# Restacking the split parts of q and k by SBUF-to-SBUF transfers, one per slot, in place of a scatter to DRAM and a gather back

**Profiler page.** How to read it: one execution, slowest core, us unless ns; L and a number is a source line. 1 busy time by engine, 2 the same in 40 slices (tenths; PEclk the granted TensorE clock), 3 DMA queues, 4 the chain that set the end, 5 groups by cost and what they waited for, 6 DMA issues and landing times. The chain is left out here.

```text
span 151.5 us, 2686 instructions
## 1 busy us (share of the span) xinstructions
PE 121.4 (80%) x910; PEld 79.8 (53%) x910; DVE 111.4 (74%) x281; ACT 83.0 (55%) x146; POOL 66.5 (44%) x63
## 2 busy tenths in 40 slices
PE   0453864569999976994988997999889999999981
PEld 0232442446666644862774664756456757666561
DVE  4589369999788899259589989689998445564562
ACT  3267457664589987770562463783238363443440
POOL 7004311498114996290030390627337636355420
PEclk9999999555799999697799999999999999999999
DMA  3956987699800070000000000000000000020002
GB/s 109 280 217 238 275 228 215 202 295 217 224 8 4 11 218 4 2 0 4 2 0 0 0 0 0 4 0 2 0 2 0 0 6 0 0 69 0 0 0 69
DMA packets 11085, 11.01 MB, mean 73 GB/s; under 512 B 880, under 2 KB 9456, under 8 KB 11072
## 3 DMA queue, kind: packets, MB, share of 16 engines
q1 hardware_dynamic: 9984, 7.87, 18.3%
q0 software_dynamic: 384, 1.67, 3.7%
q10 hardware_dynamic: 704, 1.31, 2.8%
HBM read 7.11 MB, written 3.67 MB: 71 GB/s over the span
## 5 line engine op out<-in xcount | busy, mean ns | idle before, releaser
L415 POOL TENSOR_TENSOR hlo<-QS,hhi 128x512 fp32r<-128x512 f32 (+1 forms) x24 | 31.3, 1307 | 43.8 <-ACT hhi L572 43.8
L880 DVE TENSOR_TENSOR KS<-silu,ps 128x512 f32<-128x512 f32 x24 | 16.5, 686 | 14.9 <-ACT silu L562 14.7
L562 ACT ACTIVATE silu<-ps 128x512 f32<-128x512 f32 (+1 forms) x26 | 15.4, 592 | 17.2 <-PE ps L1010 17.2
L572 ACT ACTIVATE hhi<-QS 128x512 fp32r<-128x512 f32 (+1 forms) x26 | 16.3, 627 | 13.7 <-DVE QS L897 13.7
L1010 PE MATMUL ps<-x2hi,w13hi 128*128 128x512 f32 (+1 forms) x52 | 22.0, 423 | 1.1 <-DVE KS L880 1.0
L1010 PE MATMUL ps<-x2hi,w13lo 128*128 128x512 f32 (+1 forms) x52 | 20.8, 400 | 0.0
L1010 PE MATMUL ps<-x2lo,w13hi 128*128 128x512 f32 (+1 forms) x52 | 20.7, 398 | 0.0
L762 DVE TENSOR_REDUCE negmax<-ps 128x8 f32<-128x1024 f32 x16 | 18.9, 1213 | 0.9 <-PE ps L1010 0.9
L520 ACT ACTIVATE PT<-ps 128x1024 f32<-128x1024 f32 x16 | 16.3, 1017 | 2.8 <-PE ps L1010 2.6
L897 DVE TENSOR_TENSOR QS<-KS,ps 128x512 f32<-128x512 f32 x24 | 16.2, 681 | 0.1
L1010 PEld LDWEIGHTS ps<-x2hi,w13hi 128*128 128x128 f32 (+1 forms) x52 | 9.8, 189 | 5.0 <-DVE KS L880 2.4
(11 more groups left out here) (146 smaller groups left out, 218.2 us busy)
## 6 DMA issues: line engine op xcount, KB each, us to landing
scr_k<-kpart SPq DMA_DIRECT2D x4, 384.0 KB, 3.5
scr_q<-qpart SPq DMA_DIRECT2D x4, 384.0 KB, 2.9
KS<-scr_k SPq DMA_DIRECT2D x8, 192.0 KB, 3.5
QS<-scr_q SPq DMA_DIRECT2D x8, 192.0 KB, 4.1
w_stage<-in_w13T ACTq DMA_DIRECT2D x1, 816.0 KB, 5.6
w_stage<-in_w13T POOLq DMA_DIRECT2D x1, 816.0 KB, 6.3
w_stage<-in_w2T POOLq DMA_DIRECT2D x1, 768.0 KB, 5.7
x_sb<-in_x SPq DMA_DIRECT2D x1, 384.0 KB, 6.1
```

Source lines behind the costliest of these rows:

```text
L415: pool.tensor_tensor(hlo[0:n, s % HBUF, :], hact[0:n, s % HBUF, :], hhi[0:n, s % HBUF, :].bitcast(F32), ALU.subtract).then_inc(hlo_done, 1)
L562: act.activation(silu[0:n, s % 2, :], ps[0:n, GB[s % 2], :], ACT.Silu).then_inc(silu_done, 1)
L572: act.activation(hhi[0:n, s % HBUF, :], hact[0:n, s % HBUF, :], ACT.Copy).then_inc(hhi_done, 1)
L880: dve.tensor_tensor(su[:, s % 4, :], silu[:, s % 2, :], ps[:, UB[s % 2], :], ALU.mult).then_inc(u_read, 1)
```

**Starting point.**

| what | value |
|---|---|
| time, median of 2 runs | 154.29 us (154.08 to 154.5) |
| profiled execution | 153.25 us, span 151.5 us |
| PE busy | 121.4 us (80%) |
| DVE busy | 111.4 us (74%) |
| ACT busy | 83.0 us (55%) |
| POOL busy | 66.5 us (44%) |
| HBM read, written | 7.11 MB, 3.67 MB |

**Task.**

```python
def proj(x, W, bias):                       # b=8, s=128, d=128, H=16 heads, DK=8
    return (x @ W.T + bias).reshape(b, s, H, DK).transpose(0, 2, 1, 3)
q = proj(layernorm(x), Wq, bq); k = proj(ctx, Wk, bk); v = proj(ctx, Wv, bv)
attn = softmax(einsum('bhqd,bhkd->bhqk', q, k) / sqrt(DK))
x = x + tanh(g_xattn) * (einsum('bhqk,bhkd->bhqd', attn, v) merged @ Wo.T + bo)
x = x + tanh(g_ffn) * ffn(layernorm(x))     # routed top-4 of 16 experts, and a shared one
```

**Modification.** The feature order of Wq, Wk, bq and bk is permuted on the host, so that a projected row p belongs to head pair p mod 8. Each slot of a stack is then filled by one transfer from SBUF to SBUF (128 partitions, one row of tokens each) into every eighth row of `QS` or `KS`; the scratch tensors are gone. A part is written once, and the transfers repeat it: 6 transfers for each of 6 chunk tensors (256, 256 and 512 tokens, for k and q), issued as the parts come ready. The stacks now have 64 rows for a head, of which slots 6 and 7 hold the maxima and ones for the maxima's rows; unused rows of `QS` are zeroed, so there are four new fills of `QS` (one on DVE, one on POOL, two on ACT). The maxima of a batch go by one transfer, not two. The layer norm of batches 2 to 7, before one group, is now two (2 to 3, 4 to 7), the second around `split(2)`. Batches 4 to 7 of q and k are split as one chunk of 512 tokens, so `split(6)` and `split(7)` are gone.

```diff
-KROWS = NS * DK
-MROWS = KROWS + MPARTS
+HROWS = 8 * DK
+MROW = NS
+        def set_keys(eng, quarter):
+            eng.memset(stack_quarter(KS, quarter), ONES2).then_inc(stack_set["k"][min(quarter, 2)], 1)
+        def set_queries(eng, quarter):
+            eng.memset(stack_quarter(QS, quarter), 0.0).then_inc(stack_set["q"][min(quarter, 2)], 1)
...
-        def gather(eng, n):
...
-            for ph in range(2):
-                src = scr[t][c][HP * DK * ph:HP * DK * (ph + 1), :]
-                rows = slice(64 * ph, 64 * ph + KROWS)
-                eng.dma_start({"q": QS, "k": KS}[t][c // 2][rows, :, cols],
-                              src.rearrange("(h d) (s t) -> (d s) h t", d=DK, s=NS)
-                              ).then_inc(stacked[t][c], 16)
+        def restack(eng, n, part_no):
             t, c = PROJ[n]
+            h, at = divmod(CHUNKS[c].start, HT)
+            cols = slice(at, at + CHUNKS[c].stop - CHUNKS[c].start)
+            for slot in range(NS):
+                if SLOTS[t][slot] == part_no:
+                    eng.dma_start({"q": QS, "k": KS}[t][h][slot:128:HROWS // DK, :, cols],
+                                  part[t][c][:, part_no, :]).then_inc(stacked[t][c], 16)
...
-                sp.dma_start(scr[t][c], part[t][:, c % 2, :, :].rearrange("p s t -> p (s t)"))\
-                    .then_inc(scr_out[t][c], 16)
+            def restack_all(n):
                 t, c = PROJ[n]
+                sp.wait_ge(stack_set[t][c], 2 if c == 2 else 1)
+                sp.wait_ge(proj_moved, n + 1)
+                restack(sp, n, 0)
+                sp.wait_ge(mid_ready, n + 1)
+                restack(sp, n, 1)
+                sp.wait_ge(low_ready, n + 1)
+                restack(sp, n, 2)
+            for n in range(SPLIT_BY_DVE):
+                restack_all(n)
             for b in range(B):
                 h, ts = tok(b)
                 sp.wait_ge(mt_copied, b + 1)
-                for ph in range(2):
-                    n = MPARTS * HP
-                    sp.dma_start(QS[h][64 * ph + KROWS:64 * ph + MROWS, :, ts],
-                                 mT_sb[n * ph:n * ph + n, b % 2, :]).then_inc(m_in[b % 2], 16)
+                sp.dma_start(QS[h][MROW:128:HROWS // MPARTS, :, ts],
+                             mT_sb[:, b % 2, :]).then_inc(m_in[b % 2], 16)
+                if b < 2:
+                    restack_all(SPLIT_BY_DVE + b)
...
+            act.wait_ge(zero_set, 1)
+            set_queries_by_copy(2)
+            set_queries_by_copy(3)
+            guess_rstd(0, LN_GROUPS[0])
             act.wait_ge(kp_in, 16)
             first_part(0)
-            copy_first_part(0)
             move_xnT(0)
-            guess_rstd(1, slice(QB, B))
+            guess_rstd(1, LN_GROUPS[1])
             first_part(1)
+            act.dma_start(w_stage[:, 0:NE * NI + NI], w13T[:, 0, :]).then_inc(w1_in, 16)
             first_part(2)
-            copy_first_part(1)
+            move_xnT(1)
+            guess_rstd(2, LN_GROUPS[2])
             act.preload_act_table_set("exp_and_others")
+            first_part(3)
+            first_part(4)
+            second_part(4)
+            move_xnT(2)
...
             dve.wait_ge(x0_in, 16)
-            ln_all_stats(slice(0, QB))
-            ln_refine(0, slice(0, QB))
-            ln_apply(x_sb, slice(0, QB))
-            dve.wait_ge(x1_in, 16)
-            ln_all_stats(slice(QB, B))
+            ln_all_stats(LN_GROUPS[0])
+            ln_refine(0, LN_GROUPS[0])
+            ln_apply(x_sb, LN_GROUPS[0])
             dve.wait_ge(kp_in, 16)
             split(0)
+            dve.wait_ge(x1_in, 16)
+            ln_all_stats(LN_GROUPS[1])
             split(1)
-            ln_refine(1, slice(QB, B), ln_ready)
-            ln_apply(x_sb, slice(QB, 2 * QB))
+            ln_refine(1, LN_GROUPS[1])
+            ln_apply(x_sb, LN_GROUPS[1])
+            ln_all_stats(LN_GROUPS[2])
             split(2)
+            ln_refine(2, LN_GROUPS[2], ln_ready)
             split(3)
             split(4)
...
-                if i == 1:
-                    split(6)
...
-                if i == 1:
-                    split(7)
```

More of the change, by code:

```diff
@@ L98, in flamingo @@
         identF, identB = sb("identF", [128, 128]), sb("identB", [128, 128], BF16)
-        rest = sb("rest", [128, 2, QT])
-        part = {"q": sb("qpart", [128, 2, NS, QT], BF16), "k": sb("kpart", [128, 2, NS, QT], BF16)}
+        rest_near, rest_far = sb("rest_near", [128, 4, QT]), sb("rest_far", [128, 2, HT])
+        part = {t: [sb(f"{t}part{c}", [128, 3, CHUNKS[c].stop - CHUNKS[c].start], BF16)
+                    for c in range(NC)] for t in "qk"}
+        zero = sb("zero", [128, 1])
         QS = [sb(f"QS{h}", [128, HP, HT], BF16) for h in range(NHALF)]
@@ L146, in flamingo @@
         o_sb = xb_sb
-        scr = {t: [nc.dram_tensor(f"scr_{t}{c}", [H * DK, NS * QT], BF16, kind="Internal").ap()
-                   for c in range(NQ)] for t in "qk"}
         ps = stack.enter_context(nc.psum_tensor("ps", [128, 8, 512], F32))
@@ L156, in flamingo @@
         ident_ready, bident_ready, consts = sem("ident_ready"), sem("bident_ready"), sem("consts")
-        vpad_ready, stack_set = sem("vpad_ready"), [sem(f"stack_set{c}") for c in range(NQ)]
+        vpad_ready, zero_set = sem("vpad_ready"), sem("zero_set")
+        stack_set = {t: [sem(f"{t}_stack_set{c}") for c in range(NC)] for t in "qk"}
         xb_ready, sel_ready, wsplit = sem("xb_ready"), sem("sel_ready"), sem("wsplit")
@@ L161, in flamingo @@
         kproj, qproj, vproj = sem("kproj"), sem("qproj"), sem("vproj")
-        proj_moved, rest_ready, slots_ready = sem("proj_moved"), sem("rest_ready"), sem("slots_ready")
+        proj_moved, rest_ready = sem("proj_moved"), sem("rest_ready")
         whi_ready = sem("whi_ready")
-        first_copied, mid_ready, low_ready = sem("first_copied"), sem("mid_ready"), sem("low_ready")
+        mid_ready, low_ready = sem("mid_ready"), sem("low_ready")
         ln_ready, xn_rest_ready = sem("ln_ready"), sem("xn_rest_ready")
-        scr_out = {t: [sem(f"scr_out_{t}{c}") for c in range(NQ)] for t in "qk"}
-        stacked = {t: [sem(f"stacked_{t}{c}") for c in range(NQ)] for t in "qk"}
+        stacked = {t: [sem(f"stacked_{t}{c}") for c in range(NC)] for t in "qk"}
         var_ready, rstd_guess = sem("var_ready"), sem("rstd_guess")
@@ L202, in bank, with stack_quarter @@
             return ps[:, n, 0:cols]
-        def set_stacks(eng, c):
-            cols = slice(QT * (c % 2) // 2, QT * (c % 2) // 2 + QT // 2)
-            eng.memset(KS[c // 2][:, :, :].bitcast(F32)[:, :, cols], ONES2).then_inc(stack_set[c], 1)
+        def stack_quarter(stacks, quarter):
+            cols = slice(QT * (quarter % 2) // 2, QT * (quarter % 2) // 2 + QT // 2)
+            return stacks[quarter // 2][:, :, :].bitcast(F32)[:, :, cols]
+        def set_keys(eng, quarter):
+            eng.memset(stack_quarter(KS, quarter), ONES2).then_inc(stack_set["k"][min(quarter, 2)], 1)
+        def set_queries(eng, quarter):
+            eng.memset(stack_quarter(QS, quarter), 0.0).then_inc(stack_set["q"][min(quarter, 2)], 1)
         def w13_half(n):
@@ L233, in wait_u_read, with rest @@
                 eng.wait_ge(h_done, s + 1)
-        PROJ = [(t, c) for c in range(NQ) for t in "kq"]
+        PROJ = [(t, c) for c in range(NC) for t in "kq"]
         PROJ_BANK = {("k", 0): 0, ("q", 0): 1, ("k", 1): 4, ("q", 1): 5, ("k", 2): 3, ("q", 2): 4}
-        MID, LOW = {"q": (3, 4), "k": (1, 4)}, {"q": 5, "k": 2}
         def proj_ps(t, c):
-            cols = slice(QT * (c == 3), QT * (c == 3) + QT)
-            return ps[:, PROJ_BANK[t, min(c, 2)], cols]
-        def gather(eng, n):
+            return bank(PROJ_BANK[t, c], CHUNKS[c].stop - CHUNKS[c].start)
+        def rest(n):
+            return rest_near[:, n, :] if n < SPLIT_BY_DVE else rest_far[:, n - SPLIT_BY_DVE, :]
+        def restack(eng, n, part_no):
             t, c = PROJ[n]
[L251 to L254, removed]
-            for ph in range(2):
-                src = scr[t][c][HP * DK * ph:HP * DK * (ph + 1), :]
-                rows = slice(64 * ph, 64 * ph + KROWS)
-                eng.dma_start({"q": QS, "k": KS}[t][c // 2][rows, :, cols],
-                              src.rearrange("(h d) (s t) -> (d s) h t", d=DK, s=NS)
-                              ).then_inc(stacked[t][c], 16)
+            h, at = divmod(CHUNKS[c].start, HT)
[4 more added lines that the diff above has]
+                                  part[t][c][:, part_no, :]).then_inc(stacked[t][c], 16)
         def send_out(eng, n):
@@ L274, in _ @@
             sp.dma_start(ctx1_sb[:, :], ctxT1).then_inc(ctx1_in, 16)
-            def spread(n):
+            def restack_all(n):
                 t, c = PROJ[n]
[L279 to L283, removed]
-                sp.dma_start(scr[t][c], part[t][:, c % 2, :, :].rearrange("p s t -> p (s t)"))\
-                    .then_inc(scr_out[t][c], 16)
[L287 to L296, removed]
```

(95 more changed lines are left out.)

**Predicted.** The change was taken to act on what stands ahead of attention, with later stages only shifted. 154.3 + 0.3 (start of attention) - 1.2 (first batches) = 153.4 us, range 150.3 to 155.9.

**After the run.**

| | before | after |
|---|---|---|
| time, median | 153.9 us | 157.66 us |
| profiled execution, span | 153.25 us, 151.5 us | 158.05 us, 156.3 us |
| PE busy | 121.4 us | 123.5 us |
| DVE busy | 111.4 us | 111.2 us |
| ACT busy | 83.0 us | 79.5 us |

What follows compares the result with a forecast made beforehand.

Steps and rivals of the forecast that it cites:

- The wait for the first q stack goes, but a later release of POOL's normalizations takes its place, so that attention starts where it did.: Start of attention: 1.95 us wait removed, POOL's release 3.6 us later, first scores near 20.7 us, plus 0.3 us.
- A transfer takes half a microsecond to issue.: First q chunk: six transfers issued from about 11 to 13.5 us, half a microsecond each, landed near 16 us.
- The first batches gain 1.2 us.: First batches: fewer DVE splits, no ACT slot copies, small maxima operations stretched beside POOL's run; minus 1.2 us.
- The later stages take the shift as it is.: Later attention and expert stages: untouched, so they carry the earlier shift with no further gain or loss.
- its rival: 36 transfers on one queue delay batches 4 to 7; attention stalls 2 us, 155.9 us; slower by over 2% given 0.07.
- The cost of a stall is its length: Attention, in the rival case: delayed stacks and maxima transfers stall it by 2 us, for 155.9 us.

**Why the prediction was wrong.**

The main cause of the slowdown: the last transfers of the last q chunk run into the 816 KB load of w3, a weight of the experts that POOL fetches. They are issued last on one queue, from 31.85 to 35.63 us, the load starts at 33.48 us, and those issued behind its start take 6.0 us to land in place of 2.4. PE stands still for 4.38 us before the scores of batch 4. With the load held back until they had landed, and nothing changed in the order of SyncE's queue, they landed in 2.4 us, the stall was gone, and the kernel took 153.89 us in place of 157.66 (four executions, the slowest 154.93). With the last k chunk issued 3 us earlier, so that the q chunk was out before the load, it took 153.02 us.

The forecast was 153.4 us, in a range up to 155.9; measured were 157.66 us, ratio 1.024 (1.0197 to 1.0282). Step by step:

- *The wait for the first q stack goes, but a later release of POOL's normalizations takes its place, so that attention starts where it did.* Held. The release came 3.1 us later (forecast 3.6) and the first scores at 20.13 us (forecast 20.7, before 20.45). With the last k chunk issued early and the layer norm back in one group POOL was released at 13.1 us and the scores began at 18.23 us.
- *A transfer takes half a microsecond to issue.* Too low: 0.63 us each in the last q chunk, and the six of the first q chunk went out from 11.57 to 15.82 us, where 11 to 13.5 was forecast. That did no harm at the start. But 30 of the 36 transfers, and the maxima between them, keep SyncE's queue occupied nearly without a break from 11.6 to 36.3 us, except for 2.4 us in which it waits for the maxima of batch 0 while the k chunk has been ready since 20.8 us.
- *The first batches gain 1.2 us.* Held: the maxima of batch 3 start 1.19 us earlier (33.72 and 34.91 us). Of this 0.73 us is the small operation on the maxima beside POOL's run, 0.89 us in place of 1.62. In the traces of the two kernels that differ from the kernel after in the load of w3 alone, the gain was 1.01 and 0.77 us.
- *The later stages take the shift as it is.* This step failed. The prediction counted no wait behind batch 3, though SyncE's order was in the diff, and put a stall there only as its rival, at 2 us (which on top of 153.4 gives 155.4 us, not the 155.9 it names). It was 4.38 us. The mechanism of the rival, many transfers on one queue, was only half of it: the queue alone, with the load out of the way, costs no stall. What was not counted is a transfer on another queue, POOL's, that starts in the middle of the issues and multiplies their landing time by 2.5.
- *The cost of a stall is its length* (so the rival counted it). It was more. The scores of batch 4 are 3.1 us late (1.2 us gained, 4.4 lost), but batch 5 is 4.75 us late. The windows of the kernel after (us; busy us of PE, PEld, DVE, ACT, POOL with counts; granted clock; DMA share; GB/s) show why:

```profile
39.00:40.00 1.00, 0.00 (x0) 0.00 (x0) 0.00 (x0) 0.00 (x0) 0.00 (x0) 1.00 0.77 150
40.00:41.00 1.00, 0.00 (x0) 0.01 (x1) 0.00 (x0) 0.00 (x0) 0.00 (x0) 0.76 0.07 12
41.00:44.00 3.00, 2.85 (x24) 1.73 (x26) 1.26 (x3) 0.00 (x0) 0.00 (x0) 0.50 0.00 0
44.00:47.00 3.00, 3.00 (x43) 2.20 (x42) 1.56 (x2) 1.94 (x4) 0.00 (x0) 0.50 0.03 8
47.00:48.00 1.00, 1.00 (x19) 0.80 (x19) 0.75 (x4) 0.47 (x2) 0.00 (x0) 0.83 0.00 0
```

After some 4 us without a matmul the granted clock is at 0.50, the 1.2 GHz level, just as PE takes up work again, and stays there until after 47 us, with PE busy nearly all the time. The kernel before had a stretch at 0.50 as well, and a longer one, but it had ended by 40 us:

```profile
30.00:37.00 7.00, 5.24 (x75) 4.07 (x77) 6.93 (x6) 4.32 (x6) 6.47 (x9) 0.50 0.95 249
41.00:48.00 7.00, 6.65 (x138) 4.86 (x134) 5.99 (x15) 6.50 (x12) 1.92 (x1) 1.00 0.04 9
```

The distance from the maxima of batch 4 to those of batch 5 follows the clock in all seven profiled kernels. It is 4.08 or 4.09 us in the four where the clock was back at 1.00 by about 40 us (the kernel before, the early k chunk, and the two with the load of w3 held), and 5.67 to 5.83 us in the three where it stayed at 0.50 until 45.8 to 47.3 us (the kernel after, the load cut to 96 columns, and the early k chunk with one layer-norm group). So the other 1.65 us are the slow clock. That the stall is what brought it is only in part shown: the three are those with the longest waits of PE between 33 us and batch 4's maxima, but that is 1.69 us in one and over 4.3 us in the other two, against 1.14 us at most in the four, and no run kept the stall and changed the clock. The Trainium skill, page "TensorE: Matmul & The Clock Gate", section "Part 1: The HAM clock gate (the "warmup" mystery)", has these two levels, half rate after idleness and full rate after sustained work. In the stretch shown the trace agrees: 0.50 after 4.38 us of idling, and full again at 47.4 us, after 6 us of work.

That loads issued by different engines disturb each other is also in the Trainium skill, page "DMA: Bandwidth & Descriptors", section "Issuing engines are not separate DMA queues": transfers started by any engine run on the same 16 DMA engines and interleave. The trace agrees, with 2.4 us against 6.0 for the same three transfers.

**What to carry to other kernels.**

When a change multiplies the number of transfers, lay out the times at which each will be issued, one after another at the measured cost of an issue, up to the last consumer, and mark every bulk load on any queue that begins within that stretch; a transfer issued just behind the start of a bulk load may land only when that load does, here after 6 us in place of 2.4, and the loss is real when an engine is about to need it. An order of issue in which a transfer that is ready stands behind a wait for something else is the first thing to mend: here it was worth 4.6 us of 157.7. A stall of PE can cost more than its length when the engine works on at the lower clock afterwards: here 1.65 us more than the 4.38 us of the stall.

**What was not expected of the hardware.**

- An 8 KB transfer is hit as hard as 128 KB. The transfer of one batch's maxima, issued 0.6 us behind the start of the 816 KB load, let PE on 4.9 us after its issue; with the load held back it was 2.0 us.
- The landing times jumped. Three transfers of the last q chunk, issued before the load's start, took 2.3 to 2.5 us, the three behind it 5.9 to 6.2 us. The load itself, issued at 33.48 us, took 6.8 us, so it and the last q transfers landed within about a microsecond of each other.
- PE's granted clock was at 0.50 from 34 to 37 us while PE worked, rose to 1.00 while it stood still, and was back at 0.50 by 40.6 us, 0.4 us before it took up work: it was at full rate when nothing could use it.
- Issuing a transfer of 128 partitions took SyncE 0.54 to 0.66 us in most cases, but in each of the six kernels with the new transfers one issue between 27.5 and 30.1 us took far longer, 1.15 to 2.35 us. POOL started its 3.8 us run on the weights' low parts within 0.8 us of it each time. Whether that is the reason was not tried.
